# Cross-attention on one core: the order of passes and feature tiles in the context projections

**Trace summary.** The page is one execution under the profiler, slowest core; times in us unless marked ns, Lnnn a source line. Parts: engine busy times, 40 slices in busy tenths (PEclk is TensorE's granted clock), DMA queues, the critical chain, the costliest instruction groups (busy, mean ns, idle before and its releaser), DMA issues.

```text
span 546.6 us, 8943 instructions
## 1 busy us (share of the span) xinstructions
PE 539.1 (99%) x3193; PEld 441.8 (81%) x3193; DVE 365.7 (67%) x485; ACT 242.2 (44%) x423; POOL 71.3 (13%) x51
## 2 busy tenths in 40 slices
PE   7999999999999999999999999999999999999997
PEld 7999998786777878877788777887787887778866
DVE  5636007999777766767767777677776677776732
ACT  6625135765453345434453443445433544334330
POOL 0002001612120022002300042002300220000000
PEclk9999999999999999999999999999999999999999
DMA  8652022421321133113321222223212321131112
GB/s 300 245 183 76 13 83 83 139 61 50 126 69 46 64 107 117 47 45 101 107 77 46 83 97 83 66 84 98 63 63 66 127 74 44 63 107 48 59 59 96
DMA packets 36519, 48.75 MB, mean 89 GB/s; under 512 B 15578, under 2 KB 15834, under 8 KB 36496
## 3 DMA queue, kind: packets, MB, share of 16 engines
q1 hardware_dynamic: 36496, 48.44, 27.5%
HBM read 33.40 MB, written 11.87 MB: 83 GB/s over the span
## 4 chain that ended last, share of the span: by engine, by line
PE 90%; DVE 6%; ACT 2%; DMA 1%; issue 0%; SPq 0%; ACTq 0%; DVEq 0%
PE psum L570 47%; PE psum L589 12%; PE psum L622 12%; PE psum L633 11%; PE psum L700 6%; DVE work L474 2%; ACT work L353 1%; DVE arena L437 1%; DMA work<-wk 1%; ACT work L373 1%; DVE work L452 1%; PE psum L602 1%; DVE smax L450 1%; DVE ssum L462 1%; DVE ssum L468 0%
## 5 line engine op out<-in xcount | busy, mean ns | idle before, releaser
L570 PE MATMUL psum<-arena 128*128 128x512 f32 (+1 forms) x1215 | 291.0, 391 | 0.0
L570 PEld LDWEIGHTS psum<-arena 128*128 128x128 f32 x1215 | 221.4, 188 | 44.4 <-issue 1.7
L353 ACT ACTIVATE work<-work 128x616 f32<-128x616 f32 x80 | 57.5, 719 | 157.2 <-DVE work L452 157.1
L437 DVE TENSOR_TENSOR arena<-psum,arena 128x512 fp32r<-128x512 f32 x80 | 54.4, 685 | 100.1 <-ACT arena L357 91.5
L312 POOL TENSOR_TENSOR arena<-xstage,arena 128x512 fp32r<-128x512 f32 x35 | 58.9, 1700 | 323.2 <-ACT arena L366 323.2
L622 PEld LDWEIGHTS psum<-arena 128*128 128x128 f32 x480 | 69.3, 189 | 31.2 <-issue 31.2
L373 ACT ACTIVATE work<-psum 77x512 f32<-77x512 f32 x160 | 85.1, 583 | 8.2 <-PE psum L633 8.2
L622 PE MATMUL psum<-arena 128*128 128x308 f32 x480 | 88.4, 319 | 0.0
L633 PE MATMUL psum<-ident,work 128*77 128x128 f32 x640 | 83.3, 273 | 1.8 <-ACT work L373 1.0
L633 PEld LDWEIGHTS psum<-ident,work 128*77 128x77 f32 x640 | 75.0, 147 | 8.2 <-ACT work L373 1.5
L450 DVE TENSOR_REDUCE smax<-psum 128x8 f32<-128x616 f32 x80 | 63.3, 791 | 13.9 <-PE psum L622 13.6
(11 more groups left out here) (25 smaller groups left out, 93.9 us busy)
## 6 DMA issues: line engine op xcount, KB each, us to landing
xstage<-xT SPq DMA_DIRECT2D x37, 256.0 KB, 3.3
io<-xT SPq DMA_DIRECT2D x37, 256.0 KB, 2.9
outT<-io SPq DMA_DIRECT2D x37, 256.0 KB, 2.1
arena<-k_s SPq DMA_DIRECT2D x160, 19.2 KB, 2.1
work<-wk SPq DMA_DIRECT2D x8, 320.0 KB, 5.1
work<-wv SPq DMA_DIRECT2D x8, 320.0 KB, 5.1
work<-ctxT SPq DMA_DIRECT2D x8, 308.0 KB, 4.7
work<-wq SPq DMA_DIRECT2D x5, 320.0 KB, 5.1
```

The costliest lines, as they stand in the source:

```text
L353: nc.scalar.activation(p, p, ACT.Exp, scale=SCALE).then_inc(exp_done, 1)
L437: return nc.vector.tensor_tensor(dst_lo, whole, dst_hi.bitcast(F32), ALU.subtract)
L570: last = nc.tensor.matmul(psum[:, bank, cols], w[:, a, k, m * P:(m + 1) * P], moving[:, c, k, cols], start=(k == 0 and i == 0), stop=(k == ...
```

**Starting point.**

- time, median of 3 runs: 549.06 us (548.92 to 549.54)
- span of the profiled execution: 546.6 us
- time of the profiled execution: not listed apart from the three runs
- TensorE matmul busy: 539.1 us (99%), 3193 matmuls
- TensorE weight loads busy: 441.8 us (81%), 3193
- VectorE busy: 365.7 us (67%)
- ScalarE busy: 242.2 us (44%)
- GpSimd busy: 71.3 us (13%)
- context matmuls (L589) busy: 69.8 us, 480 of 128x308
- granted TensorE clock: full in all slices

**Reference program.**

```python
q = heads(x @ to_q_w)            # x: 8 x 512 x 640
k = heads(ctx @ to_k_w)          # ctx: 8 x 77 x 1024
v = heads(ctx @ to_v_w)
p = softmax(q @ k.T / sqrt(32))
out = merge(p @ v) @ to_out_w + to_out_b + x
```

**Modification.** In each contraction tile the loop over the passes moves outside the loop over the feature tiles. Before, a bank gets its three passes one after the other; after, the first pass goes through the five banks, then the second, then the third. In the first contraction tile of group 0 the HI·HI pass stood apart already and stays so. The wait for a bank's release stands ahead of its first matmul in the group, and the signal that a bank is ready behind its last.

```diff
-                        for m in range(G):
-                            if k == 0 and (group, m) in bank_last:
-                                of_k, moved = bank_last[group, m]
-                                pe.wait_ge(k_moved if of_k else v_moved, moved)
-                            for a, c in tiles:
+                        for a, c in tiles:
+                            for m in range(G):
+                                if k == 0 and (a, c) == tiles[0] and (group, m) in bank_last:
+                                    of_k, moved = bank_last[group, m]
+                                    pe.wait_ge(k_moved if of_k else v_moved, moved)
                                 last = nc.tensor.matmul(psum[:, group_banks[group][m], 0:HALF],
                                                         w[:, a, k, m * P:(m + 1) * P],
                                                         ctx_s[:, c, k, half * HALF:(half + 1) * HALF],
                                                         start=k == 0 and (a, c) == PASSES[0],
                                                         stop=k == KC - 1 and (a, c) == PASSES[2])
-                            if k == KC - 1:
-                                last.then_inc(kv_ready, 1)
+                                if k == KC - 1 and (a, c) == PASSES[2]:
+                                    last.then_inc(kv_ready, 1)
```

**Outcome.** About level: a run takes 0.23% more time than it did.

| | before | after |
|---|---|---|
| time, median of 12 runs | 549.11 us (548.45 to 549.69) | 550.20 us (549.74 to 551.25) |
| ratio | 1 | 1.0023, 95% interval 1.0015 to 1.0032 |

The kernel became slower by 1.1 us between the medians, with an interval of 0.8 to 1.8 us (0.0015 and 0.0032 of 549 us; the ratio itself, 1.0023, stands for 1.3 us). The profiled execution of the kernel after took 550.75 us, with a span of 548.7 us; the span before was 546.6 us. That is one execution against one, so the 2.1 us between them are not the effect.

What follows compares the result with a forecast made beforehand. TensorE was taken to bound the kernel where the change acts. Stalls of 0.35 and 0.8 us plus 0.2 us of restarts, about 1.3 us, gave 550.4 us, range 549.0 to 551.6 us.

Steps and rivals of the forecast that it cites:

- No gain in rate: Context matmuls: the 14 ns each takes above 128 ns of columns is untouched by banks, so no gain was expected.
- The strongest way to the other side: Context matmuls: 14 ns come from accumulating into one bank; alternating saves 6.7 us on 480, giving 543.7 us; chance of faster 0.10.
- Shorter distance between a bank's end and its next use: Group boundaries: first bank ends 4 matmuls before its group's last instead of 12; fourth is written after 3 instead of 9.
- The size of the waits: First two group boundaries: stalls of 0.35 us and 0.8 us at the fifth feature tile, plus 0.2 us restarting weight loads.
- The pace of the moves: Emptying key banks: ScalarE and VectorE each take 0.43 us a bank; bank 0 is free about 1.2 us after its last matmul starts.
- The fourth group and the delayed splits: Group 3 doesn't stall behind the 3.41 us query projection; operand splits delayed about 1 us have 10 us or more slack.
- On TensorE's path to the end: Whole kernel: the stalls and restarts, about 1.3 us, lie on TensorE's path and so reach the end.

**Why the prediction was right, but for one term read off wrongly.**

The prediction was 550.4 us, with a range of 549.0 to 551.6; the time is 550.20 us, against 549.11 before. The main cause of the 1.1 us is that TensorE waits for VectorE to finish with the keys in PSUM banks at two group boundaries, which costs 0.52 us at the first and 0.82 us at the second by the marks that ScalarE's first copies leave in the traces. With the passes reordered in the first and last contraction tile alone the kernel took 550.32 us; with them reordered in the six others only it took 549.20 us, beside 549.21 us before. Below, "the stretch" is the time from the start of the second contraction tile of the first group to the query projection, 345 matmuls, 49.27 us before the change.

- **No gain in rate.** The prediction took the 14 ns that a matmul costs above its 128 ns of columns as a cost that the banks don't touch, because 512-column matmuls that stay in one bank for 15 in a row carry the same 14 ns. That held: changing banks at every step in six of eight contraction tiles left the stretch at 49.30 us, against 49.27. The strongest way to the other side, 543.7 us by losing these 14 ns on 480 matmuls (6.7 us below the 550.4 with the waits, so 542.4 without them), did not occur. The 14 ns include some start-up: between two marks inside the stretch a matmul takes 141.3 ns, 13 above its columns. The Trainium skill, in "TensorE: Matmul & The Clock Gate", section "Wait — 56ns, not 53.3ns?", gives columns divided by 2.4 GHz plus about 2.5 ns for matmuls back to back, 131 ns for these 308 columns as an estimate from that page. The trace has 141 ns for these pairs of a weight load and a matmul, and the measurement decides.
- **Shorter distance between a bank's end and its next use.** It was said that from a bank's last matmul to the end of its group 12 matmuls become 4, and from the next group's start to that bank's first use 9 become 3, and that VectorE's move would then end too late. That held. At the second boundary the chain of waits goes through ScalarE's copy and three moves of VectorE (41.62 to 42.88 us) to the matmul at 42.92 us, the third move being that of the bank that the fifth feature tile takes. In the Trainium skill, "PSUM — Partial Sum Buffer", section "Engine vs sequencer instructions" says that matmuls start and complete in program order. The trace agrees: behind the matmul that waits until 42.92 us none goes ahead, though the group's four other banks are free by 42.15 us.
- **The size of the waits.** 0.35 us was expected at the first boundary, 0.8 at the second and 0.2 for restarts, 1.35 in all. The marks give 0.52 and 0.82 with the restarts in them. By the starts of single matmuls, and against the usual 0.141 us, the waits are 0.43 us at the first boundary and 0.83 at the second, and the restarts 0.10 and 0.11. A restart is visible in that the weight load and its matmul start together, at 42.92 us, and the next matmul follows after 0.25 us instead of 0.14: of the load's 0.19 us, about 0.1 stays open.
- **The pace of the moves, a term read off wrongly.** The prediction took 0.43 us as what ScalarE and VectorE each need for a bank, from five copies in 2.11 to 2.15 us. In the kernel before that was the pace at which TensorE finished banks, three matmuls of 0.141 us each. With all banks ending within four matmuls, ScalarE made its five copies in 1.71 us instead of 2.11 and VectorE its five in 2.02 instead of 2.16. But a single move of VectorE takes 0.48 us. So the first bank is free 1.34 us after its last matmul starts (23.34 to 24.68 us), not 1.2, and the fourth feature tile, which was to pass just in time, waits too: 0.18 us at the first boundary and 0.20 at the second. The sum changes little because the two errors nearly cancel, which is luck: the bank that the fifth tile of the third group needs was put at 2.05 us behind the start of the first bank's last matmul, and came free at 2.10 (40.82 to 42.92 us).
- **The fourth group and the delayed splits cost nothing.** It was said that the query projection (3.41 us), which stands between the third and the fourth group, hides the moves at that boundary, and that the splits of the operands into high and low part, which ScalarE and VectorE do later when the copies come later, have slack. The pieces of TensorE's chain from there on are as long as before: 3.41 us, then 6.34 us for the fourth group's first 45 matmuls.
- **On TensorE's path to the end.** The stretch grew by 1.41 us and the time by 1.1, within an interval of 0.8 to 1.8. In the changed order with all five banks of a group taken over from the group before, the stretch grew by 3.28 us and the time by 3.1 (2.1 to 3.8); in the old order the same five banks cost nothing (549.37 us). So nearly all of a wait here reaches the end. Whether the last 0.2 to 0.3 us are absorbed later is not settled; they are within the runs' scatter.

**What to carry to other kernels.**

Turning a loop over passes outside the loop over tiles pushes all tiles' ends to the end of the group and all their starts to its front, so the time left to empty a PSUM bank shrinks, here from 21 matmuls to 7. Count the matmuls between a bank's last write and its next first write, and compare them with the engines' moves, before changing the order. If the other order is wanted, keep the old one in the first and last contraction tile: that took the whole cost away here (549.20 us). A row of moves that is fed one by one shows the pace of the matmuls (0.43 us here), neither the time of one move (0.48 us on VectorE) nor the pace of moves that stand ready (0.39 us).

**What the runs showed of the hardware.**

Whether neighbouring accumulating matmuls write the same PSUM bank or different ones made no difference at 308 columns and full clock: 49.27 us for 345 of them with three in a row in each bank, 49.30 us with the bank changing at every step in 270 of them.

A short wait of TensorE can hide from the list of matmul waits. The change lost 1.4 us in this stage, of which that list shows 0.4 us; the rest lies under the recorded ends of the matmuls before. The idle time of the weight loads (1.3 us), and the distance between two marks that other engines leave (1.34 us), showed nearly all of it.

Behind a wait the weight load and its matmul start together, and the next matmul follows after 0.25 us instead of 0.14, at both boundaries. So a wait whose next matmul is free to go costs about 0.1 us more than its own length.
